# Class-token products from fp16 high and low parts, with their weights streamed in twice

## The edit

The class tokens and their weights are split into fp16 high and low parts. A hidden block is 5 fp16 products (before: 2 fp32 calls) and a candidate block 3 fp16 products with the weights moving (192 columns), one pass over all of them instead of two halves; what is turned back before now comes out the right way, and half of it is moved between partitions by DMA. All ten weight tiles are loaded once for their absolute maximum (VectorE, steps 1 to 4, ten buffers) and once more to be scaled and split (ScalarE high, VectorE low, steps 7 to 11). The loads are issued behind a step's transposes; none are left in the slots. The hidden layer stands behind steps 12, 13 and 14, the candidates behind 15 and 16, the last sum behind 17.

```diff
+        def item(k):
+
+            if k < 2 * NATOM:
+                return k < NATOM, k % NATOM
+            return k >= 3 * NATOM, (k + NATOM - 1 if k >= 3 * NATOM else k) % NATOM
+
+        def staged(k):
+
+            inner, a = item(k)
+            width = 2 * HID if inner else KH * D
+            if k < 8:
+                return wmax[:, k, 0:width]
+            if k < 10:
+                return wst[:, k - 8, 0:width]
+            if not inner:
+                return raw[:, width * a:width * a + width]
+            if a == NATOM - 1:
+                return raw[:, NATOM * KH * D:NATOM * KH * D + width]
+            return (wst, wmid)[a // 2][:, a % 2, :]
...
-            mid_slot = {-4: load_rest_c, 1: lambda: load_weights(0), 3: lambda: load_weights(1), 23: load_class_biases,
-                        24: lambda: load_ain1(0, 1), 25: lambda: load_ain1(1, 2), 26: lambda: load_ain1(2, 4),
-                        27: lambda: load_ain1(4, 5)}
+                eng.dma_start(abin_sb[:, :, :], abin).then_inc(ld_abin, 16)
+
+            mid_slot = {-4: load_rest_c, 1: lambda: load_weights(0), 3: lambda: load_weights(1), 23: load_class_biases}
             mid_slot.update({4 * k - 6: lambda k=k: load_text(k) for k in range(1, NB // 4)})
-            mid_slot.update({29 + a: lambda a=a: load_aout(a) for a in range(3)})
...
                 for j in range(2):
-                    eng.dma_start(hcls[:, j, :],
-                                  rows_cls[3 * j:3 * j + 3].rearrange("n b d -> (n b) d")).then_inc(ld_hcls, 16)
+                    for k in range(3):
+                        eng.dma_start(hcls[NB * k:NB * k + NB, j, :], rows_cls[2 * k + j]).then_inc(ld_hcls, 16)
                 eng.dma_start(gw_sb[:, :, :, :], gatew).then_inc(ld_gate, 16)
                 eng.dma_start(gb_sb[:, :, :], gateb).then_inc(ld_gate, 16)
-                eng.dma_start(ain2_sb[:, 0:2, :], ain2[:, 0:2, :]).then_inc(ld_ain[1], 16)
-
-            def load_more():
-                eng.dma_start(ain2_sb[:, 2:NATOM, :], ain2[:, 2:NATOM, :]).then_inc(ld_ain[2], 16)
+                load_stages(0, 2)
...
+            def load_stage(k):
+                if k >= 2 * NATOM:
+                    eng.wait_ge(cw_peak, 2 * NATOM)
+                if k >= 18:
+                    eng.wait_ge(hc_sum, 5)
+                inner, a = item(k)
+                eng.dma_start(staged(k), ain[a] if inner else aout[a]).then_inc(ld_wst[k % 10], 16)
+
+            def load_stages(first, last):
+                for k in range(first, last):
+                    load_stage(k)
...
+            class_loads = {1: (2, 5), 2: (5, 8), 3: (8, 10), 6: (10, 13), 7: (13, 16), 8: (16, 18), 9: (18, 20)}
+
             def step(c):
                 if c:
                     turn2(c + 1)
+                if c in class_loads:
+                    load_stages(*class_loads[c])
...
-            schedule(slot, step, {0: load_classes, 1: load_more, 2: load_rows_c, 3: lambda: load_aout(3),
-                                  4: lambda: load_aout(4), 12: class_out})
+            def load_biases():
+                eng.wait_ge(cw_low, 2 * NATOM)
+                eng.dma_start(biases[:, :, :, :], about).then_inc(ld_biases, 16)
+
+            def move_cand():
+                eng.wait_ge(k_moved, 2)
+                for j in range(2):
+                    for k in range(3):
+                        eng.dma_start(cand[NB * k:NB * k + NB, j, :], cand0[NB * j:NB * j + NB, k, :]).then_inc(ld_cand, 16)
+
+            schedule(slot, step, {0: load_classes, 2: load_rows_c, 12: load_biases, 16: move_cand, 17: class_out})
...
             def turn_classes():
 
-                eng.wait_ge(k_xcls, 2)
+                eng.wait_ge(k_vhi, 1)
+                eng.wait_ge(k_vlo, 2)
                 eng.wait_ge(p_exp, 2 * NB)
+                out = ps_ct[:, 0:288].bitcast(F16).rearrange("p (k n) -> p k n", k=3)
                 for j in range(2):
-                    w = slice(96 * j, 96 * j + 96)
-                    eng.transpose(ps_ct[0:DH, w], xcls[:, j, 0:DH], ident32[0:96, 0:96])
-                    mm = eng.transpose(ps_ct[0:DH, 192 + 96 * j:288 + 96 * j], xcls[:, j, DH:D],
-                                       ident32[0:96, 0:96])
+                    for k in range(3):
+                        mm = eng.transpose(out[:, k, 96 * j:96 * j + 96], vcls[:, j, 128 * k:128 * k + 128],
+                                           ident[0:96, 0:96])
                 mm.then_inc(k_turned, 1)
 
+            def turn_class_peaks():
+                eng.wait_ge(cw_max, 3)
+                eng.wait_ge(k_xct, 1)
+                eng.transpose(ps_ct[0:3, 0:128], cpeak[:, :], ident32[:, :]).then_inc(cw_turned, 1)
+
+            def spread_class_peaks():
+                eng.wait_ge(cw_diag, 1)
+                eng.matmul(ps_ct[:, 128:131], ones[:, :], diag[:, :], start=True, stop=True).then_inc(cw_peaks, 1)
+
             def class_hidden(first, last):
 
                 if first == 0:
-                    eng.wait_ge(k_xct, 2)
-                    eng.wait_ge(ld_ain[0], 16 * 7)
-                    eng.wait_ge(ld_ain[1], 16)
-                if first == 2:
-                    eng.wait_ge(ld_ain[2], 16)
+                    eng.wait_ge(k_xct, 1)
+                    eng.wait_ge(cw_kept, 1)
+                    eng.wait_ge(cw_high, 2 * NATOM)
+                    eng.wait_ge(cw_low, 2 * NATOM)
+                else:
+                    eng.wait_ge(k_gelu, KH * first)
                 for a in range(first, last):
-                    n0, dn, n, _ = atom_tokens(a)
+                    t = slice(a, a + 4, 3) if a < 3 else slice(3 * (a - 3), 3 * (a - 2))
                     for q in range(KH):
-                        u = 2 * a + q // 3
-                        if q % 3 == 0 and u >= 2:
-                            eng.wait_ge(k_gelu, 3 * (u - 1))
-                        out = ps_ch[u % 2][:, 96 * (q % 3):96 * (q % 3) + NB * n]
+                        out = hidden_place(a, q)
                         w = slice(128 * q, 128 * q + 128)
-                        eng.matmul(out, ain1_sb[:, a, w], xct1[:, n0:n0 + dn * (n - 1) + 1:dn, :],
-                                   start=True, stop=False)
-                        mm = eng.matmul(out, ain2_sb[:, a, w], xct2[:, n0:n0 + dn * (n - 1) + 1:dn, :],
-                                        start=False, stop=True)
-                        if q % 3 == 2:
-                            mm.then_inc(k_hid, 1)
-
-            def class_outputs(half):
-
-                if half == 0:
-                    eng.wait_ge(k_gelu, NATOM * KH)
-                    eng.wait_ge(ld_aout, 16 * NATOM)
-                else:
-                    eng.wait_ge(k_biased, NATOM)
-                m, d0 = DH, (DH, 0)[half]
-                out = ps_ct[0:m, 0:384].rearrange("p (r n b) -> p r n b", r=2, n=NCLS)
-                for a in range(NATOM):
-                    n0, dn, n, r = atom_tokens(a)
-                    for q in range(KH):
-                        mm = eng.matmul(out[:, 1 - r, n0:n0 + dn * (n - 1) + 1:dn, :],
-                                        aout_sb[:, a, q, d0:d0 + m],
-                                        gt[:, q, 1 - r, n0:n0 + dn * (n - 1) + 1:dn, :],
-                                        start=(q == 0), stop=(q == KH - 1))
-                    mm.then_inc(k_cand, 1)
-
-            def class_back(j):
-
-                if j:
+                        eng.matmul(out, ain_hi[:, 0, a, w], xct[:, 0, t, :], start=True, stop=False)
+                        eng.matmul(out, ain_hi[:, 0, a, w], xct[:, 2, t, :], start=False, stop=False)
+                        eng.matmul(out, ain_lo[:, 0, a, w], xct[:, 0, t, :], start=False, stop=False)
+                        eng.matmul(out, ain_hi[:, 1, a, w], xct[:, 1, t, :], start=False, stop=False)
+                        mm = eng.matmul(out, ain_lo[:, 1, a, w], xct[:, 1, t, :], start=False, stop=True)
+                mm.then_inc(k_hid, last - first)
+
+            def class_outputs(a):
+
+                r, at = (1, 2 * a) if a < 3 else (0, 4 * (a - 3))
+                if a == 3:
+                    eng.wait_ge(k_pad, 4)
+                    eng.wait_ge(k_ghi, NATOM)
+                    eng.wait_ge(k_glo, classes_before(NATOM))
+                if a == 2:
                     eng.wait_ge(k_out, 2)
-                else:
-                    eng.wait_ge(k_biased, 2 * NATOM)
-                for r in range(2):
-                    out = ps_ct[0:96, D * r:D * r + D]
-                    eng.transpose(out[:, 0:DH], cand1[:, r, 3 * j:3 * j + 3, :], ident32[0:DH, 0:DH])
-                    mm = eng.transpose(out[:, DH:D], cand2[:, r, 3 * j:3 * j + 3, :], ident32[0:DH, 0:DH])
-                mm.then_inc(k_back, 1)
+                out = (ps_ct if a >= 2 else ps_ch[0])[:, D * (a % 2 if a < 3 else a - 3):][:, 0:D]
+                for q in range(KH):
```

(245 more changed lines are left out.)

58 lines of the change are left out of this document (34 added, 24 removed).

## The computation

```python
h = tok(x) ; h = concatenate([h, txt], axis=1)          # 32 images, 273 rows of 192
h = h + attn(layernorm(h))                              # causal attention, softmax
x = layernorm(h)
cls_tokens, patch_tokens = x[:, :6], x[:, 6:]
patch_out = gelu(patch_tokens @ fc1_w.T + fc1_b) @ fc2_w.T + fc2_b      # 192 -> 768 -> 192
hid_all = gelu(einsum('bnd,ahd->bnah', cls_tokens, atom_in_w) + atom_in_b)   # 5 atoms, 192 -> 768
sh_pair = hid_all[:, arange(6)[:, None], src, :]        # each class: its own two atoms
route_candidates = einsum('bnrh,nrdh->bnrd', sh_pair, atom_out_w[dst]) + atom_out_b[dst]
# softmax gate over the two routes; the stronger route's candidate times its probability
h = h + concatenate([chosen_cand * chosen_w, patch_out], axis=1)
```

## Baseline

| | |
|---|---|
| time, median of three runs | 431.82 us (427.4, 431.82, 432.02) |
| the profiled execution: time, span | 432.43 us, 430.6 us |
| busy, share of the span | PE 97%, PEld 81%, DVE 69%, ACT 58%, POOL 40% |
| chain that ended last | PE 74%, DVE 7%, POOL 6%, ACT 4%, DMA 4%, issue 3% |
| L960 ACT, high part of the gelu, 128x512 f32 to f16 | x108, mean 699 ns |
| L1404 DVE, low part of the gelu, 128x512 | x108, mean 767 ns |
| L983 ACT, class gelu, 128x64 and 128x96 | x30, median 315 ns |
| aout_sb load, 576 KB | 4.7 us to landing |
| DMA rate, slices of 0.7 us within 217 to 245 us | up to 367 GB/s |
| xt transposes by DMA | x82, median 3.4 us to landing |

### Its profile

The page is one execution under the profiler, slowest core; times in us unless marked ns, Lnnn a source line. Parts: engine busy times, 40 slices in busy tenths (PEclk is TensorE's granted clock), DMA queues, the critical chain, the costliest instruction groups (busy, mean ns, idle before and its releaser), DMA issues.

```text
span 430.6 us, 9577 instructions
## 1 busy us (share of the span) xinstructions
PE 416.5 (97%) x3526; PEld 346.8 (81%) x3526; DVE 295.4 (69%) x864; ACT 249.7 (58%) x498; POOL 172.7 (40%) x258
## 2 busy tenths in 40 slices
PE   6999899999999999899999999999999999999996
PEld 5989899999999999656669587697777766667786
DVE  0577698988898887746886356576488777666553
ACT  1143545555566645589863747737466787666662
POOL 2356533365666556710346043142235433444100
PEclk9999999999999999999998899999999999999999
DMA  7998998776899675766686040330421233332111
GB/s 223 241 251 211 208 226 193 166 185 175 193 192 210 167 180 125 134 185 133 157 115 166 2 128 2 75 75 0 75 61 41 48 75 75 88 75 65 44 32 59
DMA packets 80145, 54.40 MB, mean 126 GB/s; under 512 B 64355, under 2 KB 70348, under 8 KB 80003
## 3 DMA queue, kind: packets, MB, share of 16 engines
q1 hardware_dynamic: 80099, 53.80, 53.7%
HBM read 30.66 MB, written 7.94 MB: 90 GB/s over the span
## 4 chain that ended last, share of the span: by engine, by line
PE 74%; DVE 7%; POOL 6%; ACT 4%; DMA 4%; issue 3%; SPq 1%; DVEq 0%; ACTq 0%; POOLq 0%
PE bank L546 11%; PE bank L770 8%; PE bank L772 8%; PE bank L771 8%; PE bank L746 5%; PE bank L747 5%; PE bank L748 5%; PE bank L749 5%; PE bank L750 5%; PE bank L828 2%; DMA xt<-v 2%; DVE x L1250 2%; PE bank L604 2%; PE bank L811 2%; PE bank L809 2%
## 5 line engine op out<-in xcount | busy, mean ns | idle before, releaser
L1404 DVE SCALAR_TENSOR_TENSOR glo<-g,up,ghi 128x512 f16<-128x512 f32 (+2 forms) x108 | 82.2, 767 | 67.5 <-ACT ghi L960 67.4
L951 ACT ACTIVATE g<-bank,b_sb,down 128x512 f32<-128x512 f32 (+2 forms) x108 | 81.0, 753 | 45.7 <-PE bank L750 45.6
L770 PE MATMUL bank<-w2hi,ghi 128*128 128x192 f16 (+2 forms) x414 | 101.9, 246 | 0.0
L771 PE MATMUL bank<-w2lo,ghi 128*128 128x192 f16 (+2 forms) x414 | 101.8, 246 | 0.0
L772 PE MATMUL bank<-w2hi,glo 128*128 128x192 f16 (+2 forms) x414 | 101.8, 246 | 0.0
L960 ACT ACTIVATE ghi<-g,up 128x512 f16<-128x512 f32 (+2 forms) x108 | 75.0, 699 | 0.0
L546 PE MATMUL bank<-wtok_sb,xa_sb 128*128 128x192 f32 x384 | 69.2, 330 | 2.6 <-DMA xa_sb<-in_xa 2.6
L546 PEld LDWEIGHTS bank<-wtok_sb,xa_sb 128*128 128x128 f32 x384 | 61.8, 190 | 2.9 <-DMA xa_sb<-in_xa 2.9
L1098 POOL TENSOR_TENSOR v<-x,v 128x512 f16<-128x512 f32 (+2 forms) x18 | 20.6, 1142 | 93.5 <-ACT v L923 93.4
L1083 POOL TENSOR_TENSOR v<-x,v 128x384 f16<-128x384 f32 x32 | 28.4, 889 | 65.4 <-ACT v L896 65.4
L896 ACT CAST v<-x 128x384 f16<-128x384 f32 x32 | 16.4, 512 | 58.3 <-DVE x L1250 58.3
(11 more groups left out here) (188 smaller groups left out, 857.1 us busy)
## 6 DMA issues: line engine op xcount, KB each, us to landing
xa_sb<-in_xa SPq DMA_DIRECT2D x32, 384.0 KB, 3.6
xb_sb<-in_xb SPq DMA_DIRECT2D x16, 384.0 KB, 5.0
out_ab<-h SPq DMA_DIRECT2D x15, 384.0 KB
aout_sb<-in_aout SPq DMA_DIRECT2D x5, 576.0 KB, 4.7
h<-in_txtb SPq DMA_DIRECT2D x16, 90.0 KB, 4.1
xt<-v SPq DMA_TRANSPOSE x82, 3.4
ain_sb<-in_ain SPq DMA_DIRECT2D x2, 576.0 KB, 5.4
ain_sb<-in_ain SPq DMA_DIRECT2D x3, 288.0 KB, 3.1
```

Source lines behind the costliest of these rows:

```text
L770: eng.matmul(out, hi, w2hi[:, q, :], start=(q == 0), stop=False)
L771: eng.matmul(out, hi, w2lo[:, q, :], start=False, stop=False)
L951: eng.activation(g32[:, u % 4, 0:N], ps_f1[u % 4][:, 0:N], ACT.Gelu, bias=b1_sb[:, q:q + 1], scale=down[:, 0:1]).then_inc(gelu_done, 1)
L1404: eng.scalar_tensor_tensor(glo[:, s % 2, q, 0:N], g32[:, u % 4, 0:N], up[:, 3:4], ghi[:, s % 2, q, 0:N], ALU.mult, ALU.subtract).then_inc( ...
```

## Expected

The prediction took TensorE to bound the steps where the change acts. From 431.8 us it took off 8 us of TensorE work, added 1.8 us and took off 1.7 us for the clock: about 424 us, range 417 to 431.

## Timing with the edit

Run time went up by 2.0%.

| | before | after |
|---|---|---|
| time, median of four runs (range) | 430.38 us (427.4 to 432.02) | 438.48 us (437.75 to 439.66) |
| ratio, 95% interval | | 1.0203 [1.0157, 1.0249] |
| profiled execution: time, span | 432.43, 430.6 us | 438.58, 436.8 us |

What follows compares the result with a forecast made beforehand.

Steps and rivals of the forecast that it cites:

- the splits of the weights: ACT and DVE: each weight tile costs about 1.6 to 2.1 us, two a step, against about 3.7 us free; fits, just.
- its rival: VectorE's maxima and weight splits overrun free time, or bulk loads hold up transposes: 438 us; slower by over 1% given 0.11.
- The strongest other way: Maxima and splits, or bulk loads, make TensorE wait 1 to 2 us in ten steps, clock falling after: 438 us; 0.11.
- TensorE's own gain: TensorE's class products: about 24.8 us removed, 17 us added, a gain of about 8 us.
- The removed class work: On TensorE: fp32 hidden layer 13.4 us, fp32 candidates 10.2 us, fp32 turns roughly 1 us; about 24.8 us.
- The new products: On TensorE: hidden blocks about 9.2 us, candidate products 7.5 us; with six fp16 turns 17 us.
- The candidates: On TensorE: 90 candidate products at a third of 0.25 us, 7.5 us.
- the hidden blocks: On TensorE: 30 blocks of five narrow fp16 products at 0.30 us a block, about 9.2 us.
- The late class gelus: Behind steps 12 and 13, twelve class gelus and two copies delay the next first gelu: 1.5 to 2 us in all.
- The loads: Loads of up to 2.4 MB a step, at up to 367 GB/s, still leave the transposes in time.
- The clock: Clock of 0.72 between 229 and 241 us, in the first fp32 hidden stretch, costs 3.4 us; half counted as gain, 1.7 us.

## Review

### Why the prediction was wrong

The forecast was 424 us against 431.8 us before, faster by 1.8%; measured were 438.48 us against 430.38, slower by 2% (ratio 1.0203 [1.0157, 1.0249]). The main cause is VectorE. The change gives it ten maxima and ten low parts of whole weight tiles, the gelus then wait for it (33.8 us in 11 waits), and TensorE waits for the gelus (16.3 us). With the maxima and the low parts cut to 8 columns, and TensorE making as many products of the same shapes as in the change, the kernel took 424.29 us, the gelus waited 0.4 us for VectorE and TensorE 3.9 us for gelus. With the maxima alone cut it took 430.67 us. So the two works cost 14.2 us: 7.8 us the maxima, 6.4 us the low parts. Of the low parts' share, 4.95 us go when a single tile is split one step later.

- **Where it failed: VectorE's new work was put at no loss, and its maxima had no term.** The sum priced the splits of the weights alone: 3.2 to 4 us a step (two tiles at 2.1 us are 4.2) against about 3.7 us free, "that fits, just". By their amount they did fit: a low part took 1.41 or 1.81 us (one 2.28, one 2.70), and with the maxima cut the four steps 7, 8, 9 and 11, with two splits each, took 12.4 us. The maxima, 1.34 or 1.74 us each, stood in no term of the sum, only in its rival, and they are what overran. Behind step 2 three of them take 5.1 us, after 3.3 us of the class rows' dot products; behind step 3 it is 3.9 us after 3.0, behind step 4 it is 2.6 us after 2.1 of gate arithmetic. The free 3.7 us had been read from a step without class work. The kernel before does the same dot products and gate arithmetic behind the same steps, but there TensorE's class products make steps 3, 4 and 5 last 19.3, 19.5 and 15.1 us. From 229.0 to 259.1 us, in steps 4 and 5 and the microsecond before them, VectorE was busy 28.6 of 30.1 us. Nor did the loss stay where it arose: with the maxima cut, steps 8 and 9, which hold none, fell from 13.4 to 12.4 us. The Trainium skill, Perfetto Trace Analysis, Optimization Strategy, says that a kernel can have regimes with different most-contended engines; the trace agrees, since TensorE is full in a step of before and VectorE is at 28.6 of 30.1 us here.
- **What the prediction did not see: a wait that goes both ways.** The high part of one inner weight tile is written over raw tiles that VectorE still has to read, so ScalarE waits for a low part, in front of the next step's gelus, while VectorE's low part stands behind the outputs of the step before. ScalarE lost 3.9 us, TensorE 6.1 us, and its blocks after it ran at a lower clock (mean 0.84 over the step): 21.23 us instead of 12.4. Even with the maxima cut and no backlog the step took 19.73 us. With this tile split one step later as well it took 12.41 us, and the kernel fell from 430.67 to 425.72 us. With maxima and low parts both cut the step took 12.41 us with the order as it was (ScalarE still waits 2.5 us there, TensorE does not), so its cost is part of the 14.2 us, not beside them.
- **The strongest other way.** The prediction named VectorE's maxima and splits overrunning the step, or loads that hold up the transposes, and 438 us. The first half is what happened, though in six steps and with one wait of 6.1 us in place of 1 to 2 us in each of ten. It was given 0.11; three maxima of about 1.7 us against 3.7 us of free time called for far more.
- **TensorE's own gain was larger than forecast.** The removed class work was put at about 24.8 us, and steps 3 to 11 of before give 24.2 us over 12.4 us each, the clock's 3.4 us taken off. The new products were put at 17 us and take 12.6 us (what steps 12 to 16 take over a step without class work, 16.2 us, less 3.6 us lost to late gelus). The candidates took 7.4 us, 7.5 forecast; all of the difference is in the hidden blocks, 5.2 us where 9.2 were forecast: 60 products of 64 columns last 1.75 us, 0.029 us each. The Trainium skill, TensorE: Matmul & The Clock Gate, section "Wait — 56ns, not 53.3ns?", gives N / 2.4 GHz plus about 2.5 ns between the starts of back-to-back products, 29 ns for 64 columns by an estimate from it; the trace agrees. The forecast had taken 0.30 us for a group of five, 0.06 us a product, from the last two groups with 68 columns, which have a pause between them. The groups just before them in the same trace start 0.16 us apart, 0.031 us a product:

```profile
418.39 0.19 PE L746 MATMUL bank<-xt,w1hi 128*128 128x68 f16 x1
...
418.55 0.19 PE L746 MATMUL bank<-xt,w1hi 128*128 128x68 f16 x1
...
418.71 0.19 PE L746 MATMUL bank<-xt,w1hi 128*128 128x68 f16 x1
```

- **The late class gelus, right in kind, small in size.** Put at 1.5 to 2 us; steps 13 and 14 lose 1.6 and 2.0 us, 3.6 us in all. A class gelu takes 0.41 us here and not 0.315, and twelve of them with two copies keep the next gelu away until 5 us after the hidden products end.
- **The loads do not leave the transposes in time everywhere.** With the first loads cut to 8 columns, beside the maxima, step 1 fell from 15.34 to 13.25 us and the kernel from 430.67 to 428.37 us. In the changed kernel the two waits of this kind on TensorE's products come to 1.3 us.
- **The clock, half right.** The fall in the fp32 hidden stretch is gone, as forecast, and it does come and go: of 19 further executions of the kernel before, six with a mean granted clock of 0.999 or 1.0 took 427.8 to 429.7 us, and eleven at 0.992 took 431.2 to 433.1 us. Another fall came in step 10 with the 6.1 us wait, and with maxima and low parts cut there was none at all.

The kernel without VectorE's added work takes what was forecast for the change, but partly by luck, since errors cancel: cheaper products against later gelus and transposes. A kernel that makes the maxima and low parts on another engine was not tried.

### What to carry to other kernels

Give every piece of a second engine's new work its own term, and read the free time in the very steps that get the work, with all that its list already holds there. Here the splits, about equal to the free time, cost little by their amount; the maxima, which had no term, cost 7.8 us, part of it in steps that hold none of them. When memory is reused between two engines that work in turn, look for the one instruction that waits for the other engine in front of the critical engine's supplier, and move it by a step. Measure the saved work and the new work apart: here TensorE's saving was real and larger than forecast, and its waits for gelus, 16.3 us, ate it.

### What was not expected of the hardware

TensorE's granted clock fell to its lower level (1.2 GHz) in the kernel before while the engine did not wait at all: from 233.4 us on fp32 calls start 0.43 instead of 0.22 us apart, 3.6 us into a stretch of fp32 products with 64 columns. In the changed kernels it fell during a wait of TensorE or just after one: 6.1 us in the changed kernel (mean 0.84 over the step), 4.3 us with the maxima cut (0.83 over the step), 3.3 us for a transpose with the low parts cut (0.84 between 206 and 217 us), 2.8 us for a transpose with tile 15 split later. A wait of 6.1 us on TensorE, with the lower clock that came with it, made its step 8.8 us longer.
